# Two score products of the tile ahead, moved in front of the weighted sum on TensorE

**Trace summary.** The page is one execution under the profiler, slowest core; times in us unless marked ns, Lnnn a source line. Parts: engine busy times, 40 slices in busy tenths (PEclk is TensorE's granted clock), DMA queues, the critical chain, the costliest instruction groups (busy, mean ns, idle before and its releaser), DMA issues. The chain is left out here.

```text
span 399.3 us, 12268 instructions; the slowest of 8 cores (398.6 to 399.3 us)
## 1 busy us (share of the span) xinstructions
PE 387.1 (97%) x4616; PEld 203.8 (51%) x4616; DVE 376.6 (94%) x937; ACT 368.0 (92%) x637; POOL 329.6 (83%) x279
## 2 busy tenths in 40 slices
PE   7989999999999999999999999999999999999996
PEld 3665835554454544555455545454445454545453
DVE  7897999899999999999999999999999999999774
ACT  6968897799999999999999999999999999998872
POOL 5020565699999999999999999999999999999991
PEclk9999999999999999999999999999999999999999
DMA  6999437401010101010101010101010101010100
GB/s 186 276 347 323 113 86 160 95 18 40 14 42 12 40 13 40 11 40 12 41 12 40 13 41 14 40 13 40 13 40 13 40 13 42 18 42 14 32 2 10
DMA packets 25480, 23.94 MB, mean 60 GB/s; under 512 B 18735, under 2 KB 21977, under 8 KB 24910
## 3 DMA queue, kind: packets, MB, share of 16 engines
q1 hardware_dynamic: 25422, 23.16, 22.1%
HBM read 19.55 MB, written 3.51 MB: 58 GB/s over the span
## 5 line engine op out<-in xcount | busy, mean ns | idle before, releaser
L623 POOL TENSOR_TENSOR ring<-ring,adj_sb 124x698 f32<-124x698 f32 x176 | 295.8, 1686 | 14.7 <-ACT ring L819 6.9
L819 ACT ACTIVATE ring<-t_ps 124x842 f32<-124x842 f32 (+1 forms) x176 | 146.8, 834 | 0.3 <-PE t_ps L1379 0.2
L1394 PE MATMUL o_ps<-ring,v_sb 124*9 124x339 f32 (+4 forms) x1408 | 133.1, 450 | 1.1 <-DVE o_sb L1100 0.5
L1209 PE MATMUL s_ps<-k_ops,q_ops 63*64 63x422 f16 (+3 forms) x684 | 127.6, 438 | 0.6 <-DVE part_max L1072 0.5
L1063 DVE TENSOR_REDUCE part_max<-s_ps 128x1 f32<-128x510 f32 (+1 forms) x171 | 114.3, 669 | 1.2 <-PE s_ps L1209 0.9
L1363 PE MATMUL t_ps<-q_ops,k_ops 64*64 64x512 f16 (+1 forms) x880 | 114.7, 418 | 0.7 <-DMA q_ops<-neg_max 0.2
L1072 DVE CUSTOM_DVE_ANT_0 diff<-s_ps,diff 128x422 f32<-128x422 f32 (+1 forms) x171 | 101.5, 593 | 1.2 <-ACT diff L763 0.7
L763 ACT ACTIVATE diff<-s_ps 128x422 f32<-128x422 f32 (+1 forms) x171 | 90.3, 528 | 6.0 <-PE s_ps L1209 3.1
L1209 PEld LDWEIGHTS s_ps<-pair_ops,q_ops 63*64 63x64 f16 x342 | 31.7, 182 | 92.4 <-issue 82.9
L1209 PE MATMUL s_ps<-pair_ops,q_ops 63*64 63x422 f16 (+1 forms) x342 | 76.5, 444 | 0.5 <-ACT diff L763 0.4
L1363 PEld LDWEIGHTS t_ps<-q_ops,k_ops 64*64 64x64 f16 x880 | 53.7, 189 | 30.6 <-ACT ring L819 17.5
(11 more groups left out here) (216 smaller groups left out, 316.6 us busy)
## 6 DMA issues: line engine op xcount, KB each, us to landing
adj_sb<-in_adj_t SPq DMA_DIRECT2D x2, 2708.0 KB, 22.9
k_ops<-k_split SPq DMA_DIRECT2D x68, 42.3 KB, 1.9
q_ops<-q_split SPq DMA_DIRECT2D x32, 84.6 KB, 2.4
adj_sb<-in_adj_t SPq DMA_DIRECT2D x1, 2031.0 KB, 33.3
ring<-in_wqk SPq DMA_DIRECT2D x1, 1024.0 KB, 18.8
ring<-in_adj_mine SPq DMA_DIRECT2D x1, 1001.0 KB, 9.6
v_sb<-v_rows SPq DMA_DIRECT2D x17, 47.6 KB
o_cols<-o_sb SPq DMA_DIRECT2D x45, 11.9 KB
```

The source lines that it names most:

```text
L623: tt(probs[t][A, cols], probs[t][A, cols], adj[A, t, cols], ALU.mult).then_inc(pool_probs, 1)
L819: nc.scalar.activation(probs[i][A, first:EDGES[2]], pair_ps[A, first:EDGES[2]], ACT.Exp, scale=SCALE).then_inc(exp_done, 1)
L1209: ins = mm(out[side:side + SCORE_ROWS, :], keys[:, side:side + SCORE_ROWS], moving, start=True, stop=True)
L1394: ins = mm(o_ps[32 * c:32 * c + VROW, at:at + w], v_sb[b][0:ROWS, t * VROW:(t + 1) * VROW], probs[t][0:ROWS, c0:c0 + w], start=t == 0, sto ...
```

**Timings so far.**

| what | value |
| --- | --- |
| time, median of 3 runs (lowest to highest) | 401.51 us (401.11 to 401.55) |
| profiled execution: its own time, its span | 401.05 us, 399.3 us |
| PE (TensorE matmul) busy | 387.1 us, 97% |
| DVE (VectorE) busy | 376.6 us, 94% |
| ACT (ScalarE) busy | 368.0 us, 92% |
| POOL (GpSimd) busy | 329.6 us, 83% |

**Task.**

```python
h = jnp.maximum(_layernorm(x, axis=-1), 0.0)
q = (h @ Wq.T).reshape(d, n, heads)
k = (h @ Wk.T).reshape(d, n, heads)
v = (h @ Wv.T).reshape(d, n, heads)
a = jnp.einsum('dnh,dmh->dnm', q, k) * scale
a = a + adj + adj
a = jax.nn.softmax(a, axis=2)
out = jnp.einsum('dnm,dmh->dnh', a, v).reshape(n, heads * d)
x = x + out @ Wo.T
```

**Patch.** In each turn of the loop TensorE now makes `diff_scores` and `single_scores` of the tile ahead right behind `add_adjacency`. `finish_sums`, `weighted_sum` and `extra_sum` come behind them, and `shifted_third(h, i, 2)` follows as before. The other engines' programs and all waits are the same.

```diff
                 for i in range(TILES):
                     ahead, pairs = after_tile(h, i), pairs_beside(h, i)
                     add_adjacency(h, i)
+                    if ahead:
+                        diff_scores(*ahead)
+                        single_scores(*ahead)
                     finish_sums((h - 1) * TILES + i - QUIET)
                     for tile in sums_beside(h, i):
                         weighted_sum(*tile)
                     if h == 1 and 1 <= i <= len(EXTRA_SUMS):
                         extra_sum(i - 1)
-                    if ahead:
-                        diff_scores(*ahead)
-                        single_scores(*ahead)
                     shifted_third(h, i, 2)
                     if pairs:
                         even_scores(*pairs)
```

**Predicted.** The prediction took VectorE to set the pace, with no work taken away; the copy's wait of about 0.1 us in each of 15 heads added 1.5 us on VectorE, making 403.0 us, between 400.9 and 406.0.

**Effect.** New time over old: 1.0355, so slower.

The changed kernel takes 415.64 us (median of 5 runs, 415.44 to 415.92), beside 401.48 us for the kernel before: a ratio of 1.0355, 95% interval 1.0343 to 1.0367. It is 14.2 us slower. The profiled execution took 415.58 us, its span 413.8 us against 399.3 us.

A forecast was written before the change was run, and what follows sets the result against it.

The forecast's parts named there:

- one priced wait, that of the copy: VectorE's copy of the sums, once a head: waits about 0.1 us for the same turn's weighted sum, 1.5 us over 15 heads.
- VectorE sets the pace at 1.71 us a turn: Loop on VectorE: busy 39.81 of 40 us, so earlier scores can give back only some 1.4 us over about 300 us.
- TensorE asks too early and waits until the reduction ends: TensorE at the unpaired scores' bank: asks at about 251.5 us, bank free at 251.74 us, waits some 0.25 us.
- That wait by itself has no price: TensorE's wait for the unpaired scores' bank: delays the weighted sum and third part, with no time added to the forecast.
- one more hand-over: TensorE, weighted sum between score products: costs an estimated 0.05 to 0.1 us, making its turn about as long as VectorE's.
- The 1.64 us that stood for TensorE's turn: TensorE in the loop, from one weighted sum to the next: its own turn is 1.64 us, 0.07 us under VectorE's.

**Why the prediction was right in direction and wrong in size.**

The forecast was 403.0 us, between 400.9 and 406.0, and the kernel took 415.64 us. The main cause first. In the changed kernel TensorE asks for the single PSUM bank of the unpaired scores (`single_scores`) before it makes the weighted sum, so it waits for VectorE's reduction of the last ones (`single_maximum`) to end. The weighted sum, the third part and the even scores stand behind that wait. The even scores end 2.30 us behind the start of that reduction, and VectorE's pair reduction of the next turn (`pair_maximum`), which reads them and without a wait would start after 2.30 us, starts only after 2.40 us; the product behind it waits another 0.06 us for the third part. Two turns take 3.58 us instead of 3.42 us, and once a head the copy of the sums waits besides. With only VectorE's order changed, so that the pair reduction comes 0.6 us later behind the first one, and TensorE's program left as changed, the kernel took 400.87 us instead of 415.64 us. That is the whole loss. The forecast's one priced wait, that of the copy, gave 3.5 us of it; so the time rose as forecast, but in the main for a reason that the forecast had put at nothing.

- *VectorE sets the pace at 1.71 us a turn, so nothing much can be gained.* Right. Even with the loop opened, the kernel took 400.87 us against 401.32 us, and the interval of the ratio reaches 1.
- *TensorE asks too early and waits until the reduction ends; the weighted sum and the third part come later.* Right: the unpaired scores start 0.05 us behind the end of the reduction (243.55 to 243.60 us). The wait was shorter than the 0.25 us forecast: they start 0.13 and 0.07 us behind the differences (243.47 to 243.60, 245.24 to 245.31), where in the kernel before the two start 0.01 us apart (252.10, 252.11).
- *That wait by itself has no price, as TensorE's turn stays about as long as VectorE's.* This step failed. It compared the lengths of two engines' turns and did not follow the late products to their readers. The even scores go to VectorE's pair reduction, and this reduction stands in front of the next but one that frees the bank. The loop gives about 0.16 us every two turns, some 0.75 us a head, 10 us over about 14 heads; the forecast's sum had nothing for it. The 1.64 us that stood for TensorE's turn were one turn only: the next weighted sum came 1.86 us later (253.06 to 254.92 us, below).

```profile
251.19 0.30 PE L1379 MATMUL t_ps<-adj_sb,ident_half 64*64 64x144 f16 x4
...
254.92 0.76 PE L1394 MATMUL o_ps<-ring,v_sb 124*9 124x339 f32 x8
```

- *The weighted sum now splits the score products; one more hand-over, 0.05 to 0.1 us, fills TensorE's turn.* This was wrong, though it did not enter the time. There is no further hand-over: once a turn, in both kernels, TensorE goes from score or adjacency products to the weighted sum and back. From the first of the adjacency's products to the third part, with differences, unpaired scores and weighted sum between them, it took 1.20 us before (251.19 to 252.39), and 1.17 us in the new order where nothing held it up (242.37 to 243.54, below, with VectorE's order changed). The step from the unpaired scores to the weighted sum is 0.41 us, and that from the shorter adjacency products 0.23 us (251.19 to 251.42); in both the weighted sum starts 0.07 us ahead of the shown end of the product in front. So the 0.41 us matter as a link of the loop and not for TensorE's own turn. The Trainium skill, "TensorEngine Tiling (Array Packing)", section Key Properties, says that a change of the tiling mode drains TensorE; both kernels change it equally often between the 64 x 64 products and the weighted sum's 124 x 9, which agrees with nearly equal times, and no run here shows what one drain costs.

```profile
242.37 0.29 PE L1379 MATMUL t_ps<-adj_sb,ident_half 60*60 60x144 f16 x3
...
243.54 0.48 PE L1363 MATMUL s_ps<-q_ops,k_ops 64*64 64x512 f16 x2
```

- *Once a head the copy waits for the weighted sum, 0.1 us, 1.5 us in all.* The mechanism was right, the size not: the copy came 0.86 us behind the product in front of it, 0.61 us before, so 0.25 us in each of 14 heads, 3.5 us. The weighted sum began 1.14 us behind the reduction's start and not 0.95 us (242.87 to 244.01): 0.95 us is about the reduction's 0.68 us and the 0.28 us step from the unpaired scores to the third part, while the step to the weighted sum is 0.41 us and 0.05 us pass behind the reduction's end.

Which of the two moved products does it? With the differences alone in front the kernel took 405.92 us, with the unpaired scores alone 443.28 us. The unpaired scores bring the loop; the differences in front shorten it, since they would otherwise stand between the weighted sum and the even scores. Where the 4.6 us of the differences alone come from is not settled. There the differences start 0.05 us behind the end of ScalarE's `relu_diff`, which cuts the last ones off at zero and frees their bank, in most turns, so TensorE waits for ScalarE; but with both products in front and VectorE's order changed it waits so too, at no loss. What the wait costs was not tried.

**What to carry to other kernels.**

When a product is moved ahead in an engine's program, ask which buffer it needs and who frees it: here everything behind it then waited for that release too. Follow what stands behind it to its readers and on to the next release, and compare the length of that loop with as many turns of the engine that sets the pace; an engine with room in its own turn can still be a link of a loop that has none. A loop can be opened at either end, here by moving a reader on VectorE.

The Trainium skill, "Perfetto Trace Analysis", section Optimization Strategy, says that the same gap, repeated on an engine that should be saturated, can mean that SBUF or PSUM is too small for the next tile. The traces agree in kind: the longer turn came back every second turn, behind one PSUM bank for the unpaired scores, and went away when its reader was moved; a second bank was not tried.

**What the runs showed of the hardware.**

On VectorE busy time hides short waits. Instructions that need not wait start closer than their shown lengths: the pair reduction at 243.46 us starts 0.59 us behind a reduction that is shown for 0.68 us. The next one, at 245.27 us, came 0.10 us late and shows no idle time at all, and the copy's wait shows 0.18 us of idle where its start moved by 0.25 us. A head became 5% longer on VectorE (20.50 against 19.49 us) while its busy time in a stretch of 40 us fell only from 39.81 to 39.37 us; the distances between starts showed the loss, the busy share did not.
